# Routed expert results: summed in DRAM by adding transfers, in place of fetched and summed at the end

### What does this kernel compute?

```python
def _L1_ffn_ref(hidden_states, gate_w, bias, Wg, Wu, Wd, Sg, Su, Sd):
    x = hidden_states.reshape(-1, orig_shape[-1])
    scores = jax.nn.sigmoid(x @ gate_w.T) + bias
    topk_w, topk_idx = jax.lax.top_k(scores, TOPK)
    topk_w = topk_w / (jnp.sum(topk_w, axis=-1, keepdims=True) + 1e-20)
    cw = jnp.sum(jax.nn.one_hot(topk_idx, E, dtype=x.dtype) * topk_w[..., None], axis=1)
    g = jnp.einsum('th,eih->eti', x, Wg)
    u = jnp.einsum('th,eih->eti', x, Wu)
    z = jax.nn.silu(g) * u
    zw = z * cw.T[:, :, None]
    out = jnp.einsum('eti,ehi->th', zw, Wd)
    out = out + jax.nn.silu(x @ Sg.T) * (x @ Su.T) @ Sd.T
    return out.reshape(orig_shape)
...
x = x + jnp.tanh(g_ffn[1]) * _L1_ffn_ref(_layernorm(x, axis=-1), ...)
```

### What was edited?

A row's 16 expert weights are stored beside its normalized values, so a gather brings both (528 numbers a row). VectorE picks a slot's weight (`weigh`), and ScalarE applies it as it copies the result out of PSUM. GpSimd then adds the 128 rows to an array `routed` in DRAM by an indirect transfer that adds; empty slots go to rows behind the real ones. Each such transfer waits until the one before it is done, and a buffer is written again when its transfer is done. The array is set to zero early, by 17 stores of 256 KB from the sync engine's queue. At the end 16 plain loads bring the sums back, and VectorE adds each to x. The table of ways back, the weights by choice (`wk`) and the array `ys` are gone.

```diff
-        normed = nc.dram_tensor("normed", [ROWS, N], f32).ap()
-        ys = nc.dram_tensor("ys", [ROUTED * P, N], f32).ap()
+        normed = nc.dram_tensor("normed", [ROWS, N + E], f32).ap()
+        routed = nc.dram_tensor("routed", [ROWS + P, N], f32).ap()
...
-        COMBINE_FROM = FRONT + ROUTED + 4
+        SUMS_FROM = FRONT + ROUTED + 5
+        SUMS = {SUMS_FROM: (0, 1, 2), SUMS_FROM + 1: (3, 4, 5), SUMS_FROM + 2: (6, 7, 8), SUMS_FROM + 3: (9, 10),
+                SUMS_FROM + 4: (11, 12), SUMS_FROM + 5: (13,), SUMS_FROM + 6: (14, 15)}
...
+                def store_weights(g):
+
+                    sp.wait_ge(weights_chosen, g + 1)
+                    rows = normed[GROUP * P * g:GROUP * P * (g + 1), N:N + E].rearrange("(t p) e -> p t e", p=P)
+                    sp.dma_start(rows, cw[:, GROUP * g:GROUP * (g + 1), :]).then_inc(weights_stored, 16)
...
+                    if t == 3:
+                        sp.wait_ge(zero_ready, 1)
+                        for a in range(T + 1):
+                            sp.dma_start(routed[a * P:(a + 1) * P, :], out_sb[:, 0, :]).then_inc(zeroed, 16)
+                    if t % GROUP == 3 and t > GROUP:
+                        store_weights(t // GROUP - 1)
...
-                for t in range(T):
-                    sp.wait_ge(tile_final, t + 1)
-                    sp.dma_start(out[t * P:(t + 1) * P, :], x_all[:, t, :]).then_inc(out_stored, 16)
+                sp.wait_ge(scattered, 16 * ROUTED)
+                for t in range(T + 8):
+                    if t >= 8:
+                        sp.wait_ge(tile_final, t - 7)
+                        sp.dma_start(out[(t - 8) * P:(t - 7) * P, :], x_all[:, t - 8, :]).then_inc(out_stored, 16)
+                    if t < T:
+                        sp.dma_start(comb[:, t % 8, :], routed[t * P:(t + 1) * P, :]).then_inc(sum_loaded[t % 8], 16)
...
                     if j >= 4:
                         pool.wait_ge(x_turned, j - 3)
+                        pool.wait_ge(weighed, min(j - 3, ROUTED))
...
+                def scatter(a):
+
+                    pool.wait_ge(evacuated, a + 1)
+                    pool.wait_ge(zeroed, 16 * (T + 1)) if a == 0 else pool.wait_ge(scattered, 16 * a)
+                    G.indirect_dma_start(routed, bass.IndirectOffsetOnAxis(row_to[:, a:a + 1], 0), out_sb[:, a % 3, :], None,
+                                         compute_op=ALU.add).then_inc(scattered, 16)
...
                 for j in range(GATHERS):
                     gather(j)
-                pool.wait_ge(back_ready, 1)
-                for i in range(3):
-                    pool.wait_ge(ys_stored[i], 16 * ((ROUTED - i + 2) // 3))
-                for m in range(T * TOPK):
-                    t, k = 2 * (m // 8) + m % 2, m % 8 // 2
-                    if m >= 8:
-                        pool.wait_ge(combined, m - 7)
-                    G.indirect_dma_start(comb[:, m % 8, :], None, ys, bass.IndirectOffsetOnAxis(back_rows[:, t, k:k + 1], 0),
-                                         ).then_inc(comb_loaded[m % 8], 16)
+                    if 0 <= j - 8 < ROUTED:
+                        scatter(j - 8)
...
-                    if 0 <= n - 3 and shared_tile(n - 3) is None:
-                        a = n - 3 - FRONT
-                        act.wait_ge(evacuated, a + 1)
-                        nc.scalar.dma_start(ys[a * P:(a + 1) * P, :], out_sb[:, a % 3, :]).then_inc(ys_stored[a % 3], 16)
                     if 0 <= n - 2 and shared_tile(n - 2) is None:
                         m, a = n - 2, n - 2 - FRONT
                         act.wait_ge(down_done, m + 1)
-                        at_least(act, ys_stored[a % 3], 16 * (a // 3))
-                        nc.scalar.activation(out_sb[:, a % 3, :], down_bank[m % 2][:, :], ACT.Copy).then_inc(evacuated, 1)
+                        act.wait_ge(weighed, a + 1)
+                        act.wait_ge(zeroed, 16 * (T + 1)) if a < 3 else act.wait_ge(scattered, 16 * (a - 2))
+                        nc.scalar.activation(out_sb[:, a % 3, :], down_bank[m % 2][:, :], ACT.Copy,
+                                             scale=slot_weight[:, a % 4:a % 4 + 1]).then_inc(evacuated, 1)
...
-                    own.link(V.tensor_tensor(picked[:, :, :, :], pick[:, ts, :, :], over_k(cw[:, g % 2, :, :]), ALU.mult))
-                    own.mark(V.reduce_sum(wk[:, ts, :], picked[:, :, :, :], axis=AX))
...
-                def combine(m):
-
-                    t, k = 2 * (m // 8) + m % 2, m % 8 // 2
-                    dve.wait_ge(comb_loaded[m % 8], 16 * (m // 8 + 1))
-                    if k == 0:
-                        dve.wait_ge(shared_added, added[t])
-                    else:
-                        dve.wait_ge(combined, m - 1)
-                    V.scalar_tensor_tensor(out=x_all[:, t, :], in0=comb[:, m % 8, :], scalar=wk[:, t, k:k + 1],
-                                           in1=x_all[:, t, :], op0=ALU.mult, op1=ALU.add).then_inc(combined, 1)
...
+                def weigh(a):
+
+                    dve.wait_ge(xg_loaded[a % 4], 16 * (a // 4 + 1))
+                    at_least(dve, evacuated, a - 3)
+                    own.link(V.scalar_tensor_tensor(out=slot_hot[:, a % 2, :], in0=turn_held[:, :], scalar=held_all[:, a:a + 1],
+                                                    in1=xg[:, a % 4, N:N + E], op0=ALU.is_equal, op1=ALU.mult))
+                    V.reduce_sum(slot_weight[:, a % 4:a % 4 + 1], slot_hot[:, a % 2, :], axis=AX).then_inc(weighed, 1)
+
+                def add_sum(t):
+
+                    dve.wait_ge(sum_loaded[t % 8], 16 * (t // 8 + 1))
+                    dve.wait_ge(shared_added, added[t])
+                    V.tensor_tensor(x_all[:, t, :], comb[:, t % 8, :], x_all[:, t, :], ALU.add).then_inc(tile_final, 1)
...
-                    if n == FRONT + 2:
-                        ways_back()
                     if 0 <= n + 2 - FRONT < GATHERS:
                         gathered_low(n + 2 - FRONT)
-                    if n >= COMBINE_FROM:
-                        for m in range(4 * (n - COMBINE_FROM), 4 * (n - COMBINE_FROM) + 4):
-                            combine(m)
-                for m in range(4 * (TILES + 2 - COMBINE_FROM), T * TOPK):
-                    combine(m)
+                    if 0 <= n + 2 - FRONT < ROUTED:
+                        weigh(n + 2 - FRONT)
+                    for t in SUMS.get(n, ()):
+                        add_sum(t)
```

More of the change, by code:

```diff
@@ L1301, in flamingo_program @@
         comb = sb("comb", [P, 8, N])
-        xg = sb("xg", [P, 4, N])
+        xg = sb("xg", [P, 4, N + E])
         front_hi = sb("front_hi", [P, NC, FRONT * P], f32r)
@@ L1313, in flamingo_program @@
         token_of = sb("token_of", [P, A], i32)
+        row_to = comb[:, 7, 0:A].bitcast(i32)
+        pads = comb[:, 7, A:2 * A]
+        held_all = comb[:, 7, 2 * A:3 * A]
+        pad_row = sb("pad_row", [P, 1])
+        turn_held = sb("turn_held", [P, E])
+        slot_hot = sb("slot_hot", [P, 2, E])
+        slot_weight = sb("slot_weight", [P, 4])
         lane_i = sb("lane_i", [P, 1], i32)
@@ L1328, in flamingo_program @@
         mask = sb("mask", [P, T, E])
-        cw = sb("cw", [P, 2, GROUP, E])
+        cw = sb("cw", [P, T, E])
         tot = sb("tot", [P, 3, GROUP])
@@ L1348, in flamingo_program @@
         wanted = comb[:, 1, 0:2 * A].rearrange("p (h a) -> p h a", a=A)
-        wk = sb("wk", [P, T, TOPK])
         counts = sb("counts", [P, 2, E])
@@ L1365, in flamingo_program @@
         diagonal = sb("diagonal", [P, 3, A])
-        moved = sb("moved", [P, 2, E])
-        back_rows = sb("back_rows", [P, T, TOPK], i32)
         steer = sb("steer", [1, 2, A], i32)
@@ L1371, in flamingo_program @@
         names = ("g_y", "g_turned", "g_high", "g_low", "logits_done", "exp_ready", "mask_ready", "rank_done", "pages_ready", "nothing_ready", "pages_hot", "cells_hot", "inverse_done", "inverse_ready", "tokens_found",
-                 "lanes_made", "back_ready",  "values_ready", "values_spread",
+                 "lanes_made", "weights_chosen", "weights_stored", "zero_ready", "zeroed", "weighed", "scattered", "values_ready", "values_spread",
                  "tables_ready", "order_ready", "rank_read", "w_ready", "gu_done", "silu_ready", "z_ready", "z_turned", "zt_high", "zt_low",
-                 "down_done", "evacuated", "shared_added", "x_turned", "xt_high", "xt_low", "combined", "tile_final")
+                 "down_done", "evacuated", "shared_added", "x_turned", "xt_high", "xt_low", "tile_final")
         (g_y, g_turned, g_high, g_low, logits_done, exp_ready, mask_ready, rank_done, pages_ready, nothing_ready, pages_hot, cells_hot, inverse_done, inverse_ready, tokens_found,
-         lanes_made, back_ready, values_ready, values_spread,
+         lanes_made, weights_chosen, weights_stored, zero_ready, zeroed, weighed, scattered, values_ready, values_spread,
          tables_ready, order_ready, rank_read, w_ready, gu_done, silu_ready, z_ready, z_turned, zt_high, zt_low,
```

(43 more changed lines are left out.)

### What did one profiled run look like?

One profiled execution on the slowest core, in us unless ns is written; L12 is line 12 of the kernel. 1 busy time (PEld: TensorE's weight loads), 2 busy tenths in 40 slices (PEclk: granted clock), 3 DMA queues, 4 the chain that ended last, 5 costly groups with the idle time before them and its releaser, 6 DMA issues. The chain is left out here.

```text
span 1684.5 us, 29854 instructions
## 1 busy us (share of the span) xinstructions
PE 1248.3 (74%) x8390; PEld 978.4 (58%) x8391; DVE 1054.4 (63%) x2356; ACT 673.4 (40%) x1444; POOL 772.6 (46%) x880
## 2 busy tenths in 40 slices
PE   5698889888988657000098658777999999999950
PEld 3466666666666557000098328554788888877840
DVE  7877777777777283989967984656432323222375
ACT  4677777777777323000053221000333333333310
POOL 4789998999899400000064220535221122111376
PEclk9999999999999775555599675557999999999985
DMA  7444444444355300000000003004436557777377
GB/s 242 128 139 149 154 158 131 155 157 158 123 159 159 126 1 0 0 0 0 0 1 0 0 24 120 32 1 175 153 115 258 206 206 280 276 293 278 114 239 234
DMA packets 85524, 216.63 MB, mean 129 GB/s; under 512 B 13056, under 2 KB 13312, under 8 KB 80832
## 3 DMA queue, kind: packets, MB, share of 16 engines
q1 hardware_dynamic: 61824, 154.73, 27.2%
q0 software_dynamic: 12240, 40.12, 7.9%
q10 hardware_dynamic: 11376, 20.71, 3.3%
HBM read 132.95 MB, written 82.58 MB: 128 GB/s over the span
## 5 line engine op out<-in xcount | busy, mean ns | idle before, releaser
L1480 POOL DMA_INDIRECT xg<-normed,token_of x79 | 74.6, 944 | 311.5 <-PE bank L1550 298.8
L1588 PE MATMUL bank<-ring_hi,xt_hi 128*128 (+1 forms) x356 | 147.7, 415 | 6.1 <-SPq L1426 5.0
L1071 PE MATMUL bank<-pre,y 128*128 128x128 f32 x128 | 17.9, 285 | 177.4 <-DVE y L1130 177.4
L1091 POOL TENSOR_TENSOR pre<-cst,pp 128x512 f32<-128x512 f32 x16 | 16.8, 1050 | 288.8 <-SPq L1061 262.5
L662 DVE TENSOR_REDUCE nmax<-bank 128x1 f32<-128x512 f32 x128 | 88.2, 689 | 94.3 <-PE bank L416 94.1
L1908 DVE TENSOR_TENSOR zs<-silu,bank 128x256 f32<-128x256 f32 x95 | 40.0, 421 | 169.0 <-ACT silu L1688 161.1
L1588 PE MATMUL bank<-ring_hi,xt_lo 128*128 (+1 forms) x356 | 140.7, 395 | 0.0
L1688 ACT ACTIVATE silu<-bank 128x256 f32<-128x256 f32 x95 | 36.5, 384 | 259.8 <-PE bank L1588 259.8
L1588 PE MATMUL bank<-ring_lo,xt_hi 128*128 (+1 forms) x356 | 139.8, 393 | 0.0
L1920 DVE TENSOR_TENSOR xt_lo<-bank,xt_hi 128x512 fp32r<-128x512 f32 x89 | 61.5, 691 | 122.2 <-ACT xt_hi L1711 122.0
L603 POOL TENSOR_TENSOR piece_lo<-piece,piece_hi 128x512 fp32r<-128x512 f32 x102 | 131.1, 1285 | 8.2
(11 more groups left out here) (336 smaller groups left out, 3704.5 us busy)
## 6 DMA issues: line engine op xcount, KB each, us to landing
ring_hi<-w_hi SPq DMA_DIRECT2D x18, 1536.0 KB, 7.0
ring_lo<-w_lo SPq DMA_DIRECT2D x18, 1536.0 KB, 12.3
w_hi<-piece_hi SPq DMA_DIRECT2D x102, 256.0 KB, 2.1
w_lo<-piece_lo SPq DMA_DIRECT2D x102, 256.0 KB, 2.4
ys<-out_sb ACTq DMA_DIRECT2D x79, 256.0 KB, 2.9
piece<-in_wgu SPq DMA_DIRECT2D x68, 256.0 KB, 3.6
piece<-in_wd SPq DMA_DIRECT2D x34, 256.0 KB, 3.1
ct<-in_ctx_kv SPq DMA_DIRECT2D x16, 256.0 KB, 3.1
```

Of the source, the lines that this page charges most:

```text
L1480: G.indirect_dma_start(xg[:, j % 4, :], None, normed, bass.IndirectOffsetOnAxis(index, 0)).then_inc(xg_loaded[j % 4], 16)
L1588: last = nc.tensor.matmul(gu_bank[n % 2][:, :].rearrange("p (r m i) -> p r m i", r=1, m=2), v[:, c, :], w[:, :, :, c, :], start=(c == 0 an ...
```

### How long did it take before?

| | us |
|---|---|
| median of 3 runs | 1689.59 (1689.32 to 1690.11) |
| the profiled execution's own time | 1686.61 |
| its span | 1684.5 |

### What did the forecast say?

TensorE was taken to pace the routed loop and the 64 fetches to bound the end. End -42, chain +16, zeros +4, routing -3 gave -25 us: 1664 us, between 1640 and 1750.

### What happened to the run time?

The edit cost 3.7% of the run time.

| | before | after |
|---|---|---|
| median, us | 1689.85 | 1753.18 (1751.49 to 1754.36, 4 runs) |
| ratio | | 1.0374, 95% interval 1.0356 to 1.0392 |
| span of the profiled execution, us | 1684.5 | 1749.6 |

The account below looks back on a forecast made before the run.

Parts of the forecast that it names:

- What the end gives back: After the last shared tile: dropping 64 fetches and 79 plain stores ends the span some 42 us sooner.
- the price of a transfer in the chain: Routed loop: each adding transfer takes 5.0 us, 0.2 above the tile's 4.81, costing 16 us over 79.
- The prediction's way to the slower side: Routed loop: adding transfers land after 6 us, 95 us less 42, about 1742 us; slower given 0.39.
- The two terms: Routed loop and end: the chain of adding transfers costs 16 us, the end without fetches saves 42.
- The zeros and the shorter routing work: Before the routed loop: 17 stores of zeros cost 4 us, dropped routing operations give 3 us back.

### Why was the prediction wrong?

The prediction was 1664 us, faster, with a range to 1750. The kernel takes 1753.18 us, 63 more than before. The main cause: each of the 79 transfers that add to DRAM waits for the one before it, and one takes 5.4 us from start to start when the queues are quiet and about 11.4 us beside a load of weights, where TensorE needs only 4.8 us a tile. The loop is thereby paced by the transfers, at 6.61 us: ScalarE waits for them to give its three result buffers back, and TensorE for the rows that ScalarE then readies late. With the sums split over two arrays, so that two transfers are in flight, the kernel took 1647.39 us, 2.6% less than the kernel before the change, though the single landings were no shorter (5.1 us in the median).

- What the end gives back was right. The prediction had 42 us; the end behind the last shared tile shrank from 50 us to 4.4, so 46 us. The 64 fetches were the bound there, and the 16 plain loads under the last shared tiles take their place almost for nothing.
- The step that failed is the price of a transfer in the chain. The prediction took 5.0 us: a gather's median of 4.3, and 0.5 for the addition and 0.2 for the wait, for which it had no row. The landing was well sized, 4.7 us in the median where 4.8 was taken. The wait was not: from a landing to the next start of GpSimd pass 0.77 us, not 0.2. That makes 5.44 us a period in the median, 0.6 above the tile instead of 0.2, and 43 us over the short periods instead of 16.
- The larger error in that step is that a median was used for a sum. A chain adds up every landing, the late ones too. The gathers of the kernel before showed landings up to 10.1 us among the weight loads, and the prediction named that number and then left it out of the sum. Fifteen periods above 7 us, 171 us together, cost 99 us against the tile's 4.8. With the weight loads cut to 64 KB no landing was above 6.5 us and the kernel took 1682.54 us, 71 less; the kernel before, with the same cut, took 1685.73, only 6 less than the 1692.04 of its uncut runs beside it.
- Why late landings did no harm before: the plain stores of results landed late as well, up to 10.7 us, but none waited for another, and three buffers covered them. A late landing costs only where the next transfer has to wait for it and the lost time can't be made up. When the chain was kept and only the addition taken out, the transfers still landed after up to 9.7 us, but a quiet period was 3.5 us, under the tile's 4.8, so most of the delay was made up and the kernel took 1645.41 us. Adding costs 1.6 us by the median landings (4.7 against 3.1) and 1.9 by the quiet periods (5.4 against 3.5), 0.6 of it in GpSimd's instruction (1.59 against 0.99), and that lifts the quiet period over the tile's.
- The prediction's way to the slower side had the right mechanism, a chain slower than TensorE, with 6 us a transfer and 1742 us. Measured were 6.61 us from start to start. It was put down to a second trip to DRAM that suffers twice from the weight loads, and taken as the less likely case. Measured, most transfers landed in under 5 us: of the 142 us lost, 43 came from the short periods and 99 from the late landings beside the loads.
- The two terms do not simply add up to the outcome. The 142 us that the 78 periods lose against 4.8 us each appear as 111 us at TensorE's last tile. The loop before was itself not quite at 4.8 us: its 79 stores started 4.92 us apart, which takes off 9 us. And behind the last adding transfer (1717.1 us) TensorE has 28 us left, where it had 49 us left behind the last store before (1585.0): the transfers lag. The last result was copied out of PSUM 11.0 us before its transfer started, and 3.4 us before its store in the kernel before.
- The zeros and the shorter routing work, 4 and 3 us in the prediction, cancel: the routing tables are ready 1 us sooner.

That a transfer which adds must wait for an earlier one to the same bytes is a rule of the Trainium skill ("DMA: Bandwidth & Descriptors", Rules for kernel authors): the old value is read and written back later, and nothing guards the bytes in between, so one has to wait for the earlier transfer's semaphore. No run here took that wait away without giving the transfers different arrays, so the loss of sums itself is not shown here.

How the 1.0 to 1.3 us of adding beyond GpSimd's part split into reading the old row and the addition stays open.

### What carries over to other kernels?

A transfer that adds to DRAM forms a chain with every other one on the same array; compare its start-to-start time, wait included, with the period of the loop, and take the mean among the loop's other transfers, not the median. If even the quiet period is above the loop's, more buffers cannot make the chain shorter (reckoned, not run); split the sum over two arrays, which here turned 3.7% slower into 2.6% faster. A serial chain with a quiet period below the loop's can make up for late landings (3.5 us against 4.8 here), one above it pays for all of them (5.4).

### What did the runs show of the hardware?

An adding indirect transfer of 256 KB takes GpSimd 1.59 us to issue, a plain one of the same shape 0.99; in the median the first landed 4.7 us from its start, the second 3.1. From a landing to the start of the GpSimd instruction that waited for it passed 0.77 us. Beside a weight load of 3 MB an adding transfer of 256 KB landed after about 11 us (12.1 at most), nearly as late as the load's own second half (12.6 us in the median), though it is a twelfth of the load. With the loads cut to 64 KB none landed after more than 6.5 us, and none of the plain stores of the kernel before after more than 4.3, where 10.7 had been seen. In the last stage the weights' queue moved 53.48 MB in 4896 packets, 10.9 KB each in the mean, and GpSimd's queue 42.12 MB in 17429, 2.4 KB each. By the Trainium skill ("DMA: Bandwidth & Descriptors", Queues, rings and completion order) each DMA engine takes turns between its queues packet by packet; with packets of such unequal size a small transfer would get far less than half of the bytes. The packet counts agree with that, if the profile's packets are those of the rule, but no run changed the packets alone, so it is argued and not shown.
